# Full-height, masked operands for the two matmuls of a Householder reflection

### What does this kernel compute?

```python
deg = jnp.sum(A, axis=0) + jnp.sum(A, axis=1) - jnp.diagonal(A)
d_inv_sqrt = jnp.where(deg > 0, jax.lax.rsqrt(deg), 0.0)
L_norm = d_inv_sqrt[:, None] * (jnp.diag(deg) - A) * d_inv_sqrt[None, :]
_, U = jnp.linalg.eigh(L_norm)
agg = jnp.einsum('mn,bnd->bmd', U.T, features)
h = jax.nn.relu(agg @ W1 + b1)
out = h @ W2 + b2
return jnp.einsum('nm,bmd->bnd', U, out)
```

### What does the change do?

Both matmuls now contract over all 128 partitions. The column goes in as the masked column `sc[:, 39:40]`, which is zero at and below the active rows, and the identity in `MI` is written for all partitions. The outputs are cut to the active columns: `2*(at+1)` for 128 and `at` for 64. Since L504 now reads the masked column, that column is computed on the way: five small instructions (`m0_x`, `tv_x`, `tu_x`, `tg_x`, `m_x`) and a final one, after the second update of `M`, take the place of L1201, and L504 waits for the final one. `REFLECT_COLS` goes from 1650 to 1750.

```diff
-REFLECT_COLS = 1650
+REFLECT_COLS = 1750
...
-                    x = hh.M[0:at, at:at + 1].to_broadcast([at, P])
-                    pe.wait_ge(S.column_sb, k + 1)
+                    x = hh.sc[:, 39:40].to_broadcast([P, P])
+                    own_and_unit = hh.MI[:, :].rearrange("p (h n) -> p h n", h=2)[:, :, 0:at + 1]
+                    products = E7[:, 0:2 * N].rearrange("p (h n) -> p h n", h=2)[:, :, 0:at + 1]
+                    pe.wait_ge(S.column_sb, 2 * k + 1)
...
-                    mm(E7[:, 0:2 * N], x, hh.MI[0:at, :], start=True, stop=True).then_inc(S.ax_ps, 1)
-                    mm(E6[:, N:2 * N], ident[0:N, at - 1:at].to_broadcast([N, P]), hh.M[0:N, :],
+                    mm(products, x, own_and_unit, start=True, stop=True).then_inc(S.ax_ps, 1)
+                    mm(E6[:, N:N + at], ident[:, at - 1:at].to_broadcast([P, P]), hh.M[:, 0:at],
                        start=True, stop=True).then_inc(S.rows_ps, 1)
...
-            tick(v.tensor_copy(hh.MI[0:N, N:2 * N], ident[0:N, 0:N]))
+            tick(v.tensor_copy(hh.MI[:, N:2 * N], ident[:, 0:N]))
...
+    next_x = above[:, first:at]
...
+    dve.wait_ge(S.column_sb, 2 * k + 1)
+    t_m0_x = tick(v.tensor_tensor(m0_x, M[:, first:at], next_x, ALU.mult))
     dve.wait_ge(S.ax_ps, k + 1)
...
     t_tv = tick(v.tensor_tensor(tv, vcol, ntau, ALU.mult))
+    t_tv_x = tick(v.scalar_tensor_tensor(tv_x, xcol, ntau, next_x, ALU.mult, ALU.mult))
...
     t_tu = tick(v.tensor_scalar(tu, u, ntau, None, ALU.mult))
+    t_tu_x = tick(v.scalar_tensor_tensor(tu_x, u, ntau, next_x, ALU.mult, ALU.mult))
...
     t_tg = tick(v.scalar_tensor_tensor(tg, tv, kappa, tu, ALU.mult, ALU.add))
+    after(t_tu_x)
+    after(t_tv_x)
+    t_tg_x = tick(v.scalar_tensor_tensor(tg_x, tv_x, kappa, tu_x, ALU.mult, ALU.add))
+    t_m_x = tick(v.scalar_tensor_tensor(m_x, U[:, first:at], tv_x, m0_x, ALU.mult, ALU.add))
+    after(t_m)
     after(t_tg)
-    after(t_m)
     v.scalar_tensor_tensor(M[:, rest], xrow[:, rest], tg, M[:, rest], ALU.mult, ALU.add).then_inc(S.column_sb, 1)
-
-    dve.wait_ge(S.column_sb, k + 2)
-    tick(v.tensor_tensor(xcol, M[:, first:at], above[:, first:at], ALU.mult))
+    after(t_tg_x)
+    after(t_m_x)
+    v.scalar_tensor_tensor(xcol, tg_x, alpha, m_x, ALU.mult, ALU.add).then_inc(S.column_sb, 1)
```

More of the change, by code:

```diff
@@ L1138, in reflect @@
     c, ntau, u, kappa, tv, tg = (sc[:, q:q + 1] for q in range(24, 30))
+    tu_x, tg_x, m0_x, m_x, tv_x = (sc[:, q:q + 1] for q in range(30, 35))
+    next_x = above[:, first:at]
     xcol = sc[:, 39:40]
     n2 = mx[:, at:at + 1]
+    dve.wait_ge(S.column_sb, 2 * k + 1)
+    t_m0_x = tick(v.tensor_tensor(m0_x, M[:, first:at], next_x, ALU.mult))
     dve.wait_ge(S.ax_ps, k + 1)
@@ L1189, in reflect @@
     after(t_u)
+    after(t_m0_x)
     t_tu = tick(v.tensor_scalar(tu, u, ntau, None, ALU.mult))
+    t_tu_x = tick(v.scalar_tensor_tensor(tu_x, u, ntau, next_x, ALU.mult, ALU.mult))
     after(t_tv)
@@ L1251, in tridiagonal_vectors @@
                                                 tri.QT2, tri.Z2)
+    dve.wait_ge(S.column_sb, 2 * REFLECTIONS + 1)
     v.tensor_tensor(hh.SUP[:, :], hh.M[0:N, :], tri.right[:, :], ALU.mult)
```

### Where does the old version spend its time?

One profiled execution on the slowest core, in us unless ns is written; L12 is line 12 of the kernel. 1 busy time (PEld: TensorE's weight loads), 2 busy tenths in 40 slices (PEclk: granted clock), 3 DMA queues, 4 the chain that ended last, 5 costly groups with the idle time before them and its releaser, 6 DMA issues. The chain is left out here.

```text
span 523.0 us, 8562 instructions; the slowest of 8 cores (517.4 to 523.0 us)
## 1 busy us (share of the span) xinstructions
PE 486.4 (93%) x2231; PEld 357.6 (68%) x2233; DVE 417.3 (80%) x2949; ACT 186.3 (36%) x409; POOL 175.5 (34%) x253
## 2 busy tenths in 40 slices
PE   3998999999999989999979599999999979998995
PEld 2677888888998868778656275444687838686573
DVE  4785988898887848778799689799999846784995
ACT  1434544114232311520372323111112846574345
POOL 2417444135243421421444042000000427900994
PEclk9997999999999969999989869999999989899999
DMA  6999100000000000000000000000000000700002
GB/s 159 309 328 270 54 1 2 1 2 1 2 2 0 2 1 2 1 1 1 2 1 1 1 1 1 1 1 1 1 1 1 1 1 1 120 2 0 1 1 81
DMA packets 12529, 17.77 MB, mean 34 GB/s; under 512 B 3008, under 2 KB 9664, under 8 KB 12480
## 3 DMA queue, kind: packets, MB, share of 16 engines
q1 hardware_dynamic: 9072, 14.58, 8.9%
q0 software_dynamic: 1664, 1.57, 1.8%
q10 hardware_dynamic: 1744, 1.07, 0.9%
HBM read 14.59 MB, written 1.05 MB: 30 GB/s over the span
## 5 line engine op out<-in xcount | busy, mean ns | idle before, releaser
L556 PE MATMUL ps<-arena,lstm_weights 128*128 128x256 f32 (+2 forms) x768 | 163.0, 365 | 3.6 <-POOL arena L434 3.6
L556 PEld LDWEIGHTS ps<-arena,lstm_weights 128*128 128x128 f32 x768 | 132.6, 195 | 18.2 <-POOL arena L434 4.0
L911 ACT ACTIVATE arena<-ps,w_bias 128x256 f32<-128x256 f32 (+2 forms) x126 | 46.6, 447 | 105.1 <-PE ps L556 103.7
L556 PE MATMUL ps<-arena,w 128*128 128x512 f32 x128 | 55.6, 594 | 0.0
L1144 DVE TENSOR_SCALAR ps<-ps 128x1 int32<-128x1 int32 x62 | 10.3, 167 | 45.6 <-PE ps L504 45.4
L556 PEld LDWEIGHTS ps<-arena,w 128*128 128x128 f32 x128 | 24.1, 190 | 29.9 <-issue 29.9
L836 ACT ACTIVATE arena<-ps 128x1024 f32<-128x1024 f32 x18 | 18.4, 1020 | 62.4 <-PE ps L556 62.4
L423 POOL TENSOR_TENSOR arena<-arena 128x256 f32<-128x256 f32 (+2 forms) x18 | 11.6, 647 | 86.0 <-ACT arena L911 85.9
L1307 DVE RECIPROCAL rc<-pivot 128x24 f32<-128x24 f32 x124 | 37.6, 303 | 0.0
L504 PE MATMUL ps<-M_and_identity 63*128 63x128 f32 (+61 forms) x124 | 30.9, 330 | 2.9 <-ACT w_rowsum L879 1.7
L1634 POOL TENSOR_TENSOR b_pro_low<-b_srcT,b_at_low 128x512 fp32r<-128x512 f32 x24 | 24.3, 1040 | 27.1 <-DVE b_at_low L2091 26.1
(11 more groups left out here) (460 smaller groups left out, 1101.7 us busy)
## 6 DMA issues: line engine op xcount, KB each, us to landing
lstm_weights<-in_WihT SPq DMA_DIRECT2D x4, 1024.0 KB, 14.4
lstm_weights<-in_WhhT SPq DMA_DIRECT2D x3, 1024.0 KB, 19.7
w<-in_L_W SPq DMA_DIRECT2D x1, 2048.0 KB, 22.6
w<-in_L_W SPq DMA_DIRECT2D x1, 1024.0 KB, 25.3
out<-lstm_weights SPq DMA_DIRECT2D x4, 256.0 KB, 2.8
x<-in_x ACTq DMA_DIRECT2D x2, 256.0 KB, 4.9
x<-in_x SPq DMA_DIRECT2D x2, 256.0 KB, 6.8
w_g<-in_Wg ACTq DMA_DIRECT2D x2, 256.0 KB, 8.3
```

Source lines behind the costliest of these rows:

```text
L556: ins = nc.tensor.matmul(out, lhsT, rhs, **flags)
L911: return a(GATE[:, (LSTM + u) % SLOTS, q, 0:n], gate_ps(LSTM + u, q, n), func, bias=bias[:, b:b + 1])
```

### How long did it take before?

| what | before |
|---|---|
| median of 3 runs | 526.55 us |
| profiled execution, its own time | 524.79 us |
| its span, slowest core | 523.0 us |
| TensorE / VectorE busy | 486.4 us (93%) / 417.3 us (80%) |
| reflections on VectorE, from the first layer-0 work to the last L1201 | about 12 to 264.6 us, 4.07 us each |
| L504 and L505 of the reflection at 100 us, up to the next ordinary matmul | 100.06 to 100.64 us |
| TensorE waits at the head of L504 for the update L1198 / for issue | 10.9 us in 29 / 7.1 us in 24 |
| last eigenproblem matmul (L539) | 422.06 us |
| last ordinary matmul of layers 0 and 1 (L577), first of layer 2 (L1723) | 424.79 us, 427.90 us |
| VectorE waits for TensorE at L1331 / at L1352, after the reflections | 6.1 us in 1 / 5.5 us in 3 |

### What was predicted before the run?

During the reflections VectorE's cycle was to set the pace nearly everywhere, and afterwards the eigenproblem decides layer 2's start. Reflections 4 us later and 6 us of tail relief gave -2 us: 524.5 us, range 517 to 533 us.

### Faster or slower?

Change in run time: +3.1%.

The kernel with the change takes 541.42 us (median of 4 runs, 540.74 to 543.48) for 526.73 us before (526.28 to 527.88): the ratio is 1.0309, with a 95% interval of 1.0276 to 1.0342. It is 3.1% slower. The kernels of the experiments were timed in a series of their own, and of each kernel only the runs in which no half of the chip was slowed count, which leaves one of the kernel before in that series, with 525.27 us.

The account below looks back on a forecast made before the run.

Parts of the forecast that it names:

- The small instructions' own length: On VectorE in each reflection: new one-element instructions and the masked column add 0.5 us; fewer columns give back under 0.1 us.
- the shortest cycle of VectorE: During the reflections: it grows from about 3.6 us to about 4.0 us, so VectorE sets the pace nearly everywhere.
- The reflections should take some 256 us for 252: All reflections together, including stretches where TensorE lags: they end about 4 us later, with TensorE 9 us further in ordinary work.
- The pair of matmuls, 0.35 to 0.4 us instead of 0.58, "some 12 us in all": On TensorE in each reflection: the full-height pair holds it about 0.2 us less, some 12 us in all.
- I give the tail 6 us of relief: Eigenproblem after the reflections: ordinary work further on moves TensorE's stall away from L1331, where VectorE waited 6.1 us.
- The way named as the strongest to the other side: Tail relief fails and the 0.5 us is felt in full, 62 times 0.1 us more: about 533 us.
- +4 - 6 = -2 us: Whole kernel: reflections end about 4 us later, the tail gains 6 us, giving 524.5 us.

### Why was the prediction wrong?

The kernel is 14.7 us slower (541.42 us for 526.73 us) where 2 us faster was forecast, and outside the range of 517 to 533 us. The main cause is that the new instructions on one element have both tensor inputs in SBUF and are held up there while GpSimd works. They lengthened VectorE's serial run in each reflection, which TensorE waits for. With one input of each moved to PSUM, and everything else as in the change, the kernel took 528.6 us: 13 of the 15 us were gone. The run had grown from 3.05 to 3.84 us in the mean, 49 us over 62 reflections, of which the gap between VectorE's end and TensorE's start took up about half (0.50 us before, 0.12 us after).

- **The small instructions' own length.** The prediction said that they would add 0.5 us to a run. With one of the two tensor inputs of each in PSUM the run was 3.56 us, 0.51 us over the 3.05 us before. That term was right.
- **What holds them up: the term that was missing, and the step that failed.** The prediction made the shortest cycle of VectorE 4.0 us (its run and TensorE's answer to it) from rows in which an instruction on one element takes 0.13 us of room. It looked at what the new ones do and not at where their inputs lie. Run and answer together were 4.05 us without the hold-ups and 4.37 us with them. Instructions of the change with both tensor inputs in SBUF took 0.2 us as a rule, up to 0.75 us beside a GpSimd instruction of 0.72 us, and once 0.93 us beside one of 1.26 us; 54 of 248 were long, all beside GpSimd, with 17 us more than their medians. With one input of each in PSUM none of 248 took over 0.221 us, and the run fell by 0.28 us, which is 17 us over 62. The Trainium skill, page "SBUF — State Buffer", section "Who interferes with whom", states it as a rule: a VectorE instruction with two SBUF inputs contends with a GpSimd instruction that reads SBUF, and one with at most one SBUF input outside the two-port modes does not. The measured lines agree: those with one tensor input in PSUM stayed at or under 0.221 us. The trace of the kernel before had the sign of it: the multiplication that made the masked column there, with two SBUF inputs, had a median of 0.160 us and took up to 0.680 us, but nothing waited for it.
- **"The reflections should take some 256 us for 252": mis-sized.** They took 274.6 us from VectorE's first instruction to the last (13.4 to 288.0). Even without the hold-ups they took 263.3 us and ended at 274.7 us, where the prediction had about 268. The gap between VectorE's end and TensorE's start was 0.50 us in the mean before, and I took it as room for the new instructions. It was not evenly spread: in 17 of 61 reflections it was under 0.1 us, in four it was over 2.3 us, and a longer run can fill only what stands in its own cycle. Taken cycle by cycle from the gaps of the kernel before, 0.5 us more in each run is felt as 12 us (an estimate), close to the 11 us measured without the hold-ups, where the prediction had 4 us.
- **The pair of matmuls, 0.35 to 0.4 us instead of 0.58, "some 12 us in all": nearly right in sum, by two errors that cancel.** The full-height pair held TensorE 0.46 to 0.49 us as a rule, more than forecast. The old pair held it 0.58 us only down to 33 active rows; in the last 31 reflections, of which the forecast read none, it was 0.77 us or more. So some 0.11 us was saved in each of the first 31 and 0.31 us in each of the last 31, together 13 us. The matmuls do pay: full height with one masking multiplication in place of the small instructions took 514.1 to 515.0 us, 11 us faster than before, while the small instructions with the old matmuls took 547.1 and 549.1 us, slower than the change as a whole.
- **"I give the tail 6 us of relief": it came, and larger, 9.1 us.** The part behind the reflections was 5.2 us shorter, and VectorE's wait of 6.1 us in it became 0.5 us; layer 2 then followed the last matmul of the eigenproblem after 1.9 us instead of 5.8 us, which the prediction left out. The cause is the wider spacing: with the change and the old spacing of 1650 columns VectorE's wait was 5.8 us, the part behind the reflections was 5 us longer, layer 2 followed after 5.8 us, and the kernel took 546.6 to 549.9 us. The reflections ended at 287.0 us as against 288.0 us, so the wider spacing does not hold them back.
- **The way named as the strongest to the other side** had the relief not coming and the 0.5 us felt a little more. It was not this: the relief came, the 0.5 us was right, and the slowdown came from the hold-ups and from a gap that could not be spent. Its sum was off as well: 524.5 us with 6 us of relief taken back and 62 times 0.1 us added is 536.7 us, and not 533 us.

At the start of layer 2 the sum was +4 - 6 = -2 us in the forecast and +23.6 - 9.1 = +14.5 us as measured on the profiled cores.

In the order of the times: full-height matmuls, wider spacing and one multiplication, 514.6 us; the five small instructions and the final one in place of it, without hold-ups, 528.6 us, 14 us more; the hold-ups, 541.4 us, 13 us more. The last two were measured in two series, in which the kernel before took 525.3 us (one run) and 526.7 us, so a microsecond or two of the difference is uncertain.

What stays open is why the profiled core and one other had only 0.90 of the clock from the start of layer 2 on, which is 2.6 us of the 17.1 us between the profiled spans.

### What carries over to other kernels?

A short instruction in a serial chain is costed by three things: its place in the queue, how often the chain has to wait for it, and whether both tensor inputs are in SBUF while GpSimd is at work; keep one of them in PSUM when GpSimd's instructions are several times as long as the new one (here 0.72 us and 0.21 us). A mean wait of the other engine is not room to spend: read it cycle by cycle, and count the cycles in which it is already near zero. Before a step is taken apart into small instructions to overlap it, try it in one instruction behind the old end: here that lengthened VectorE's run by 0.30 us in the mean, where the small instructions took 0.79 us.

### What did the runs show of the hardware?

An instruction on one element can be held until a GpSimd instruction on 128 x 256 ends, 0.5 us on top of its own 0.21, and in this trace which of the two began first decides. GpSimd's instructions on two SBUF tensors (`arena<-arena`, 128 x 160 to 128 x 256) overlapped one of the four long lines (L1192, L1199, L1207, L1214) 69 times in the kernel after. In the 12 where GpSimd began at least 0.07 us after VectorE, VectorE's instruction took 0.21 us, as it does alone. In the other 57 it never ended before GpSimd's, and the long ones ended 0.01 to 0.03 us behind it. So overlap alone does not cost. A `[P, 1]` scalar operand in SBUF does not count as an input in this: the instruction that forms `tg` (L1204), with its scalar and one tensor in SBUF and the other tensor in PSUM, stayed at 196 to 215 ns in all 62 reflections. A PSUM operand that is only the scalar does not help: the final masked column (L1214), with `alpha` in PSUM and both tensors in SBUF, took up to 928 ns.

For the full-height pair, fewer columns than 90 and 44 saved nothing. It held TensorE 0.46 us with 90 and 44 columns, and as long with 18 and 8 (timeline of the kernel after):

```profile
257.87 0.40 PE L506 MATMUL ps<-M_and_identity,scalars 128*128 128x18 f32 x2 [0.16 <-DVE scalars L1214]
258.11 0.37 PE L507 MATMUL ps<-M_and_identity,ident 128*128 128x8 f32 x2
258.33 3.27 PE L558 MATMUL ps<-arena,lstm_weights 128*128 128x256 f32 x14
```

Height did count. In the kernel before, the pair held TensorE 0.58 us with 33 to 63 active rows in its first matmul, but for two pairs, and 0.77 us or more from 32 rows down, with the same 128 and 64 columns; here are the last of the first kind and the first of the second, each with the ordinary matmul behind it:

```profile
134.30 0.48 PE L504 MATMUL ps<-M_and_identity 33*128 33x128 f32 x2
134.62 0.33 PE L505 MATMUL ps<-M_and_identity,ident 64*128 64x64 f32 x2
134.88 0.42 PE L556 MATMUL ps<-arena,lstm_weights 128*128 128x176 f32 x1
...
138.06 0.48 PE L504 MATMUL ps<-M_and_identity 32*128 32x128 f32 x2
138.48 0.43 PE L505 MATMUL ps<-M_and_identity,ident 64*128 64x64 f32 x2
138.84 0.42 PE L556 MATMUL ps<-arena,lstm_weights 128*128 128x176 f32 x1
```

The Trainium skill, page "TensorEngine Tiling (Array Packing)", section "Key Properties", says that a change of tiling mode drains TensorE. The jump from 0.58 to 0.78 us between 33 and 32 rows would fit it; that a drain is what takes the 0.12 to 0.32 us over the full-height pair was not tested by itself.
